# Decoder layer: order of the self-attention tail, and the experts' first layer in three fp32r terms

**Profiler page.** The page is one execution under the profiler, slowest core; times in us unless marked ns, Lnnn a source line. Parts: engine busy times, 40 slices in busy tenths (PEclk is TensorE's granted clock), DMA queues, the critical chain, the costliest instruction groups (busy, mean ns, idle before and its releaser), DMA issues. The chain is left out here.

```text
span 1004.8 us, 16405 instructions
## 1 busy us (share of the span) xinstructions
PE 841.5 (84%) x5488; PEld 512.1 (51%) x5488; DVE 638.0 (63%) x1062; ACT 464.7 (46%) x645; POOL 510.1 (51%) x344
## 2 busy tenths in 40 slices
PE   4668888876579999999999999999999986189940
PEld 3445555544355555555555555555555434167730
DVE  1666768674438778787787877787877547212216
ACT  1454656552236465555555565646555412123210
POOL 4021211120046777768686867777686905614542
PEclk9979999998789999999999999999999998589985
DMA  6791040413331011110101010111101011123404
GB/s 212 184 204 34 15 116 5 115 36 104 86 110 53 29 51 43 35 52 26 52 26 52 26 52 26 52 37 41 52 26 42 1 43 34 50 72 90 132 22 125
DMA packets 77471, 64.47 MB, mean 64 GB/s; under 512 B 5047, under 2 KB 65583, under 8 KB 77309
## 3 DMA queue, kind: packets, MB, share of 16 engines
q1 hardware_dynamic: 71708, 56.86, 20.7%
q0 software_dynamic: 3040, 6.11, 1.9%
q10 hardware_dynamic: 2688, 1.05, 0.4%
HBM read 35.59 MB, written 27.90 MB: 63 GB/s over the span
## 5 line engine op out<-in xcount | busy, mean ns | idle before, releaser
L1182 POOL TENSOR_TENSOR psum<-psum,probsx 128x1024 f32<-128x1024 f32 (+1 forms) x128 | 313.5, 2450 | 11.1
L395 DVE TENSOR_REDUCE halves<-mx 128x2 f32<-128x668 f32 x256 | 212.4, 851 | 100.1 <-PE mx L361 97.5
L1296 ACT ACTIVATE probsx<-sc 128x1024 f32<-128x1024 f32 x192 | 196.5, 1025 | 60.5 <-PE sc L1234 50.9
L1243 PE MATMUL sc<-probsx,v 128*64 128x512 f32 x768 | 178.7, 600 | 2.1 <-ACT probsx L1296 1.3
L1182 POOL TENSOR_TENSOR psum<-probsx 128x1024 f32<-128x1024 f32 x32 | 76.6, 2395 | 118.9 <-ACT probsx L1296 118.9
L1334 DVE RECIPROCAL rdenx<-denx 128x512 f32<-128x512 f32 x32 | 107.3, 3353 | 30.1 <-ACT denx L1306 30.1
L508 POOL TENSOR_SCALAR_AFFINE_SELECT probs<-probs 128x256 f32<-128x256 f32 x64 | 26.3, 423 | 170.1 <-ACT probs L864 170.1
L1243 PEld LDWEIGHTS sc<-probsx,v 128*64 128x64 f32 x768 | 50.3, 136 | 109.0 <-issue 83.6
L361 PE MATMUL mx<-ks,qs 64*128 64x334 f32 x512 | 83.1, 342 | 4.8 <-ACTq L237 4.8
L1228 PE MATMUL sc<-qs,ks 64*128 64x512 f32 x384 | 86.4, 445 | 0.4 <-ACT probsx L1296 0.4
L1234 PE MATMUL sc<-shift,ones_r 64*128 64x512 f32 x384 | 76.5, 393 | 0.0
(11 more groups left out here) (229 smaller groups left out, 1407.9 us busy)
## 6 DMA issues: line engine op xcount, KB each, us to landing
v<-vals SPq DMA_DIRECT2D x32, 384.0 KB, 3.1
vals<-vout SPq DMA_DIRECT2D x20, 512.0 KB, 3.8
w<-wpair SPq DMA_DIRECT2D x30, 256.0 KB, 3.1
xslots<-empty SPq DMA_DIRECT2D x16, 325.0 KB
xe<-xslots SPq DMA_DIRECT2D x8, 325.0 KB, 3.1
yrows<-zero SPq DMA_DIRECT2D x4, 512.0 KB
wf<-in_L_ffn_c_fc SPq DMA_DIRECT2D x8, 256.0 KB, 3.4
wp<-in_L_ffn_c_proj SPq DMA_DIRECT2D x8, 256.0 KB, 3.8
```

What stands on the lines that cost most here:

```text
L395: self.maxed.done(dve.tensor_reduce(self.halves[:, k, t, :], self.mx[k][:, :, 0:HALF], AX_X, ALU.max, negate=True))
L1182: summed.done(pool.tensor_tensor(psum[s][0:n, :, :], probs[0:n, :, 0, :] if c == 1 else psum[s][0:n, :, :], probs[0:n, :, c, :], ALU.add))
L1243: last = pe.matmul(o_ps[h * DH:(h + 1) * DH, :], v[s][:, c, h * DH:(h + 1) * DH], probs[:, h, c, :], start=(c == 0), stop=(c == KC - 1))
L1296: expd.done(act.activation(probs[0:rows, :, c, :], sc[c % 2][0:rows, :, :], ACT.Exp, scale=CROSS_SCALE))
```

**Timings so far.**

- median of 3 runs: 1010.5 us (1007.84 to 1018.47)
- the profiled execution: 1006.58 us, span 1004.8 us
- TensorE busy: 841.5 us, 84% of the span
- VectorE busy: 638.0 us, 63%
- GpSimd busy: 510.1 us, 51%
- ScalarE busy: 464.7 us, 46%
- first-layer weights `wf`, to landing: 3.4 us
- second-layer weights `wp`, to landing: 3.8 us
- experts' rows `xe`, to landing: 3.1 us

**Computes.**

```python
x = layernorm(x + self_attention(x))               # 8 heads, 2 KV groups, causal
x = layernorm(x + cross_attention(ctx, x))         # 16 heads of 64; ctx has 154 rows, keys are x rows + ctx rows
# experts, top 2 of 8, at most 640 rows each
exp_batches = jnp.einsum('tec,td->ecd', sec_mask, xt)
h = jax.nn.gelu(jnp.einsum('ecd,edf->ecf', exp_batches, c_fc), approximate=False)   # first layer 128 -> 512
exp_out = jnp.einsum('ecf,efd->ecd', h, c_proj)                                     # second layer 512 -> 128
out = cb_weight.reshape(T, N_EXP * cap) @ exp_out.reshape(N_EXP * cap, d)
x = layernorm(x + out)
```

**Change tried.** In self-attention: ScalarE no longer makes the copy of the high keys for `k_one`; GpSimd copies it from `k_two`. GpSimd requests the first cross weights after half of the steps instead of at the end. SyncE stores a batch's x1 after its values instead of ahead of them, the last batch's x1 after all values. TensorE makes output rows ahead of the previous values, in the steps and in the tail, and VectorE and ScalarE follow. In the experts: VectorE splits the turned rows and the first-layer weights into high and low parts in fp32r, and TensorE makes each first-layer product of three fp32r terms instead of one fp32 product.

```diff
--- before.py
+++ after.py
@@ -451,7 +451,8 @@
         V_done = Count(m.sem("V_done"), 2 * FULL, 0)
 
         x_high = Count(m.sem("x_high"), 1, 0)
-        k_high = Count(m.sem("k_high"), 3, 0)
+        k_high = Count(m.sem("k_high"), 1, 0)
+        k_copied = Count(m.sem("k_copied"), 2, 0)
         q_high = Count(m.sem("q_high"), 1, 0)
         row_in = Count(m.sem("row_ins"), 2, 0)
         exp_done = Count(m.sem("exp_dones"), SU, 0)
@@ -509,21 +510,35 @@
                                                   pattern=[[0, 2], [1, P]], channel_multiplier=-1)
                     selected.done(last)
 
+            def copy_keys(g):
+
+                k_high.now(pool, g, 1)
+                for h in range(2):
+                    rows = slice(2 * DL * h, 2 * DL * h + DL)
+                    k_copied.done(pool.tensor_copy(k_one[rows, g % KVS, :], k_two[rows, g % KVS, :]))
+                    k_copied.now(pool, g, h + 1)
+
             context(0)
             inputs(1)
+            pool.wait_ge(zeroed, 6)
+            copy_keys(0)
             for p in range(N):
                 b, r = divmod(p, PB)
                 select(p)
+                if r % 2 == 0 and p // 2 + 1 < B * KVS:
+                    selected.now(pool, p, SU)
+                    copy_keys(p // 2 + 1)
                 if r == 2 and b and b < B:
                     cn_done.now(pool, b - 1, 2)
                     context(b)
                 if r == 1 and b + 2 < B:
                     inputs(b + 2)
+                if p + 1 == N // 2:
+                    pool.wait_ge(stored, 16 * SETUP_STORES)
+                    for s in range(2):
+                        load_pair_weights(pool, C, s, s, C["w_first"])
             pool.memset(X.nmax[:], 0.0).then_inc(X.zeroed, 1)
             pool.memset(f(X.ones_r[:]), 1.0).then_inc(X.zeroed, 1)
-            pool.wait_ge(stored, 16 * SETUP_STORES)
-            for s in range(2):
-                load_pair_weights(pool, C, s, s, C["w_first"])
 
         @block.sync
         def _(sp):
@@ -543,19 +558,22 @@
                     sp.dma_start(f(C["wpair"][:, :, part, kind, :]).rearrange("s p c -> p s c"),
                                  f(src[:, kind, :, :]).rearrange("p (s h) c -> p s (h c)", h=2)).then_inc(stored, 16)
             for b in range(B):
-                x1_done.now(sp, b, NT)
-                sp.dma_start(C["x1all"][:, b, :, :], x1[:]).then_inc(x1_kept.sem, 16)
                 for c in range(FULL):
                     n = b * FULL + c
                     v_out.now(sp, b, 2 * c + 2)
                     sp.dma_start(C["vals"][b, :, 0:P, c, :].rearrange("s p c -> p s c"),
                                  vout[:, n % VOUTS, :].rearrange("p (s c) -> p s c", s=PAIRS)).then_inc(v_kept[n % VOUTS], 16)
+                if b + 1 < B:
+                    x1_done.now(sp, b, NT)
+                    sp.dma_start(C["x1all"][:, b, :, :], x1[:]).then_inc(x1_kept.sem, 16)
             n = B * FULL
             v_out.now(sp, B, 2)
             for b in range(B):
                 sp.dma_start(C["vals"][b, :, 0:TAIL, FULL, :].rearrange("s p c -> p s c"),
                              vout[TAIL * b:TAIL * (b + 1), n % VOUTS, :].rearrange("p (s c) -> p s c", s=PAIRS)
                              ).then_inc(v_kept[n % VOUTS], 16)
+            x1_done.now(sp, B - 1, NT)
+            sp.dma_start(C["x1all"][:, B - 1, :, :], x1[:]).then_inc(x1_kept.sem, 16)
 
             sp.wait_ge(stored, 16 * SETUP_STORES)
             x1_kept.now(sp, B - 1, 16)
@@ -652,7 +670,7 @@
                 g = p % PB // 2
                 if j == 0:
                     row_in.now(pe, p, 2)
-                    k_high.now(pe, p // 2, 3)
+                    k_copied.now(pe, p // 2, 2)
                     if p:
                         exp_done.now(pe, p - 1, SU)
                     if p >= 2 and p % 2 == 0:
@@ -665,6 +683,8 @@
                     if p and b:
                         if r == 0:
                             y_done.now(pe, b - 1, 1)
+                            if b >= 2:
+                                v_out.now(pe, b - 2, 2 * FULL)
                         elif r == 1:
                             kv_full.now(pe, b - 1, 2)
                         else:
@@ -704,8 +724,8 @@
             def output_rows(b):
 
                 exp_done.now(pe, min((b + 1) * PB, N - 1), 2)
-                if b:
-                    v_out.now(pe, b - 1, 2 * FULL)
+                if b == B - 1:
+                    v_out.now(pe, b - 1, 2 * V_AT[1])
                 oT_done.now(pe, KVS * b + 1, 1)
                 for t in range(NT):
                     for g in range(KVS):
@@ -717,6 +737,8 @@
 
                 exp_done.now(pe, min((b + 1) * PB + 1, N - 1), 2)
                 lat_done.now(pe, b, NT)
+                if b == B - 1:
+                    v_out.now(pe, b - 1, 2 * FULL)
                 for t in range(NT):
                     last = pe.transpose(tail_ps[0][:, t * P:(t + 1) * P], lat[:, t, :], C["ident"][:])
                 in_turned.done(last)
@@ -761,11 +783,12 @@
                 if r == 0:
                     keys(p // 2 + 1)
                     max_row(p + 1)
+                    if b:
+                        output_rows(b - 1)
                     values_low(b)
                     if b >= 2:
+                        y_done.now(pe, b - 1, 1)
                         project_values(b - 2, range(V_AT[1], FULL), p)
-                    if b:
-                        output_rows(b - 1)
                 elif r == 1:
                     max_row(p + 1)
                     if b + 1 < B:
@@ -805,12 +828,13 @@
             max_row(0)
             for p in range(N):
                 step(p)
-            project_values(B - 2, range(V_AT[1], FULL), N)
+            output_rows(B - 1)
             X.q_low.now(pe, 0, 1)
             X.queries(pe, C, 1, 1)
             X.k_low.now(pe, 0, 1)
             X.keys(pe, C, 1, 1)
-            output_rows(B - 1)
+            y_done.now(pe, B - 1, 1)
+            project_values(B - 2, range(V_AT[1], FULL), N)
             X.q_low.now(pe, 1, 1)
             X.max_product(pe, 0, 0)
             X.k_low.now(pe, 1, 1)
@@ -837,9 +861,6 @@
                 if g >= KVS:
                     s_done.now(act, 2 * (g - KVS) + 1, SU)
                 k_high.done(act.activation(k_two[:, g % KVS, :], k_ps, ACT.Copy))
-                for h in range(2):
-                    rows = slice(2 * DL * h, 2 * DL * h + DL)
-                    k_high.done(act.activation(k_one[rows, g % KVS, :], k_ps[rows, :], ACT.Copy))
 
             def query(p):
                 q_done.now(act, p, 1)
@@ -946,8 +967,8 @@
             row(0)
             for p in range(N):
                 step(p)
+            X.high(act, 1, 1)
             values_out(B - 2, range(V_AT[1], FULL))
-            X.high(act, 1, 1)
             inputs_high(B - 1)
             values_out(B - 1, range(FULL))
             values_out(B, (0,), B * TAIL)
@@ -969,7 +990,7 @@
                 x_kept.done(dve.tensor_copy(xT[:], x_ps))
 
             def keys(g):
-                k_high.now(dve, g, 3)
+                k_high.now(dve, g, 1)
                 for h in range(2):
                     part = k_two[2 * DL * h + DL:2 * DL * (h + 1), g % KVS, :]
                     k_low.done(dve.tensor_tensor(part, k_ps[2 * DL * h + DL:2 * DL * (h + 1), :], f(part), ALU.subtract))
@@ -1066,9 +1087,10 @@
                     query(p + 2)
                 if r == 0:
                     keys(p // 2 + 1)
+                    if b:
+                        sum_rows(b - 1)
                     values_low(b)
                     if b:
-                        sum_rows(b - 1)
                         moments(b - 1)
                 elif r == 1:
                     if b:
@@ -1100,8 +1122,8 @@
             query(1)
             for p in range(N):
                 step(p)
+            sum_rows(B - 1)
             X.low(dve, 1, 1)
-            sum_rows(B - 1)
             moments(B - 1)
             norm_rows(B - 1)
             inputs(B - 1)
@@ -1656,7 +1678,8 @@
     with ExitStack() as ctx:
         m = Mem(nc, ctx)
         xe, wf, wp, x_in, w_in = (C[k] for k in ("xe", "wf", "wp", "xe_in", "we_in"))
-        xeT = [m.sb(f"xeT{s}", [P, CAP]) for s in range(2)]
+        xeT_hi, xeT_lo = zip(*(m.split(f"xeT{s}", [P, CAP]) for s in range(2)))
+        wf_hi, wf_lo = zip(*(m.split(f"wf{s}", [P, FF]) for s in range(2)))
         hT = m.sb("hT", [P, FC, CAP])
         ye = [m.sb(f"ye{s}", [P, ST, D]) for s in range(2)]
         to = [m.sb(f"to{s}", [P, ST], U32) for s in range(2)]
@@ -1664,7 +1687,10 @@
         ps_h = [m.pb(f"ps_h{k}", [P, 2, T]) for k in range(2)]
         ps_y = m.pb("ps_y", [P, 2, T])
         turned = Count(m.sem("turned_e"), 1, 2)
-        xeT_done = Count(m.sem("xeT_done"), 2, 2)
+        xe_high = Count(m.sem("xe_high"), 2, 2)
+        xe_low = Count(m.sem("xe_low"), 2, 2)
+        wf_high = Count(m.sem("wf_high"), 1, 2)
```

(34 more changed lines are left out.)

**Predicted.** Cross-attention, most of the span, was taken as untouched, and the experts as bound by a 10.1 us cycle of scaling, row landing, transposes and second layer. 1010.5 - 8 - 7.5 - 1.5 = 993.5 us, range 984 to 1003.

**Effect.** Faster: a run takes 3.4% less time than it did.

| | before | after |
|---|---|---|
| median | 1010.2 us (1007.8 to 1018.5, 4 runs) | 977.0 us (976.9 to 979.3, 4 runs) |
| ratio | | 0.966, 95% interval 0.961 to 0.972 |
| profiled execution | 1006.58 us, span 1004.8 us | 977.12 us, span 975.2 us |

The account below looks back on a forecast made before the run.

Parts of the forecast that it names:

- first cross weights: End of self-attention: requested half way through the stage, they end TensorE's 6.68 us wait and keep the granted clock; 8 us.
- the nothing forecast for the experts: Experts: the cycle stays 10.1 us, TensorE's saving becomes waiting for rows; last expert gains 1.5 us, first loses as much.
- last x1 store: Tail of self-attention: stored last, x1 frees ScalarE of a 6.96 us value-buffer wait and the half clock behind it; 7.5 us.
- the order of the output rows: Tail of self-attention: rows ahead of the last values gain about nothing, as VectorE must make low parts ahead of the moments.
- the key copies off ScalarE: Self-attention: key copies on GpSimd let VectorE start the low keys earlier; 1.5 us over the stage.
- Three fp32r terms: Experts' first layer on TensorE: three terms of 320 columns take about 3.2 us instead of 4.72 us, 1.5 us less.
- VectorE's splits: Experts: 3.2 us of splits per expert, held until the weights are in, end 0.3 us ahead of need; 0.

**Why the prediction was wrong: the tail and the experts came as summed, the steps did not.**

The prediction was 993.5 us with a range of 984 to 1003; the measured time is 977.0 us, 33 us less than before. The direction was right. The two gains forecast for the end of self-attention came, and so did the nothing forecast for the experts; one effect was left out, and one was far too small.

**The main cause.** Waits inside self-attention went away, and half of that was foreseen. Between the two traces the tail, which is what follows the last scores of self-attention, shrank from 59.1 to 43.6 us, 15.5 us. 15.5 us had been summed for it: 8 us for first cross weights that are requested half way through the stage instead of after GpSimd's last mask, and 7.5 us for a last x1 store that no longer stands ahead of the value stores. Each was put back alone: with the weights requested late the tail took 9.1 us more and the kernel 985.9 us, with the x1 store first 7.1 us more and 986.1 us, with waits of 6.02 and 6.96 us in the timeline where 6.68 and 6.96 us had been. The mechanism was right for both; that the sum agrees to a tenth is luck. The other half came from inside the 16 steps, 11.8 us up to the last scores (0.5 us of that in the setup), for which 1.5 us had been forecast.

**The step that failed: what the order of the output rows does.** The prediction judged that order only in the tail, where it said that output rows ahead of the last values gain about nothing, and put it at nothing in the steps without a word on them. The same swap is made in the first step of each batch, and in the two where a chunk of older values is due as well the steps became 4.3 and 4.8 us shorter. TensorE had made the output rows of the last batch behind that chunk, in a PSUM bank that ScalarE had first to empty; VectorE waited 2.60 us for them, and its next row maxima, behind the sum and the moments in its program, came late for TensorE, which waited 2.68 us. With the rows first those waits are 0.15 and 0.61 us. With this order alone put back the kernel took 987.7 us, 10.7 us more than the changed one (6.7 us in its traced execution, the fastest of four), and the two steps took 14.6 and 13.9 us instead of 10.3 and 9.9 us. The trace of the kernel before has these waits; the rows that the prediction works with are all of the tail, of one expert and of cross-attention.

The tail's own order of output rows was not put back alone. The weights and the store together account for 16.2 us where the tail gained 15.5 us, so nothing is left over for it; that it gains nothing is not shown beyond this.

**A term mis-sized: the key copies off ScalarE.** It was put at 1.5 us, for low keys that VectorE starts earlier. With the copies back on ScalarE the kernel took 986.6 us, 9.6 us more than the changed one; with the copies back but VectorE not waiting for them, 983.3 us. In the traces the steps end 9.1 us behind the changed kernel in the first case and 1.6 us in the second. So the mechanism named, VectorE's earlier start, is the larger part inside the steps, and it is worth more than was forecast: 3.3 us by the medians, whose ranges overlap, and 7.5 us by the traces, lower clock included. How the rest splits between ScalarE's own 1.2 us in every other step and TensorE's granted clock stays open. The clock alone does not explain the times: its mean from 50 to 80 us was 0.73 with the copies back, 0.83 without VectorE's wait, and 0.77 in the changed kernel, the fastest of the three. The effects don't add either: between the traces of the kernel before, with the copies, and of the changed kernel, the lead at the fourth step is only 2.3 us.

**What was right: the experts.** Three fp32r terms made TensorE's first layer shorter, 4.2 us instead of 4.7 us in the expert shown, though not the 3.2 us that was estimated; the row behind that estimate gives 24 products of 320 columns at 0.124 us, 3.0 us, and they started 0.145 us apart, with a gap of 0.4 us behind gelu. As forecast it bought nothing: the stage takes 98.8 us after and 98.7 us before, and with the old experts' stage in the changed kernel the time was 978.6 us, within the spread. An expert's cycle is the scaling of the last results (1.38 us), the request and landing of the rows of the next expert, their transposes, and a second layer of 4.63 us. TensorE's wait for rows grew from 2.9 to 5.6 us in all, and ahead of the first expert it waited 2.6 us for the splits, where it had waited 1.1 us for plain copies. VectorE's splits, held until the weights are in, ended 0.3 us ahead of the next product, as forecast.

**What nobody changed.** 2.8 us of the lead arose in cross-attention and the close, where the code is the same. In the close, the same sixteen matmuls take 8.73 us before and 7.03 us after:

```profile
813.75 8.73 PE L1434 MATMUL cps<-oall,wout 128*128 128x512 f32 x16
```

```profile
785.65 7.03 PE L1456 MATMUL cps<-oall,wout 128*128 128x512 f32 x16
```

The granted clock there is 0.86 from 811 to 823 us before, and 1.00 from 783 to 793 us after: TensorE stayed at the lower of its two levels, 1.2 GHz, for part of the row of matmuls in one and not in the other. No part of the change aims at this, and two of the six runs with a part put back have the long row again, so it isn't counted as a gain; with one trace of each kernel it can't be excluded that the changed kernel has the short row more often. The traced execution of before was also 3.6 us faster than its median, so the two traces show 29.6 of the 33 us.

**What to carry to other kernels.**

Read every place that a diff touches, not only the last one: a swap that is judged worthless in a tail can be worth 4.5 us in each step where the same engines meet with other work between them. In a pipeline of engines that run their programs in order, put the product first that another engine waits for ahead of its own urgent work, and a copy or store that becomes ready late behind those that free buffers. An engine that is busy 95% of a stretch need not be its limit (TensorE was, for 38.0 of the 39.9 us from 906.1 us on, among the experts before the change): add up the cycle from buffer free to load landed to next use, and if that alone is the cycle, cheaper products change nothing.

**What the runs showed of the hardware.**

A stop of TensorE costs more than its length: after the wait of 6.02 us the next matmuls of 512 columns took 0.63 us each instead of 0.39 us, and putting that wait back cost 9.1 us of tail. A store that waits in SyncE's queue holds up the stores behind it: with the x1 store first, ScalarE waited 6.96 us for a free value buffer. The Trainium skill, "DMA: Bandwidth & Descriptors", section "Anatomy of one DMA — SWDGE (gpsimd) path", says that any wait on a semaphore happens on the issuing sequencer ahead of the dispatch; the trace agrees for SyncE, as value stores of which the first had its data ready at 240.2 us were issued from 247.84 us on, behind the x1 store at 247.33 us.

Unexpected was how far stretches move that no edit touches. The close had its short form in five of the eight traces and its long form in three, 1.7 us apart at the first row of matmuls alone (a wait of ScalarE of 7.83 or 9.5 us behind it). Among traces with the same code for them, the setup up to the first query product varied by 1.3 us, and the experts' stage by 2.3 us. The Trainium skill, "TensorE: Matmul & The Clock Gate", section "What's actually happening", says that the number of matmuls that run at the lower clock varies from run to run of the same kernel. The runs agree in kind: the mean granted clock of the four executions of the changed kernel lay between 0.933 and 0.944. So costs of single parts, measured by putting each back, carry a few microseconds that are not theirs: the five parts sum to 10.7 + 9.6 + 9.1 + 8.9 + 1.6 = 39.9 us, for a change of 33. How much of the excess is this scatter, and how much comes from parts whose effects overlap, is not shown.
